# Reordering the first batch of a hypergraph residual-norm kernel: a third x tile in its own bank by operator halves, the fourth behind W1's first products, the second ReLU ahead of the last weight roundings

## The chip, the cores and the metric

One Trainium2 chip, all eight of its cores. The 128 graphs are split evenly, sixteen to a core; every core runs the same program on its share, and no core talks to another. The metric is the device time in microseconds of the slowest core, as the median of several executions.

## The reference

For each of 128 graphs with 128 nodes and 512 features, with H = (adj != 0) and w = the first row of adj:

```
Dn = 1 / (H @ w) where that is > 0, Be = 1 / (column sums of H)
conv(v, W, b) = Dn * (H @ (Be * (H^T @ (v @ W^T)))) + b
h   = layer_norm(relu(conv(x, W1, b1)), gamma, beta)      # 1024 hidden features
y   = conv(h, W2, b2) + x
out = (r - mean(r)) / sqrt(var(r) + 1e-5),  r = x + y     # over 512 features
```

All of it is float32.

## The kernel before, in words

**Tiling.** A core works through its graphs in four batches of four graphs (GB = 4). The operator Dn H Be H^T of each graph is a 128 x 128 matrix; its transpose lies in `gt`, one 128 x 128 block a graph. In a batch, x is aggregated first: for each of the four 128-feature tiles `dt`, four float32 matmuls of 128 columns (each is two rows of the profile, so "x8") put (operator times x) transposed into one PSUM bank of 512 columns (`aggregate_x`, L381; matmuls L396). ScalarE rounds the bank to `ath` (L667) and VectorE makes the residual `atl` = bank - `ath` (L951); the same is done to W1 (`w1h`, `w1l`) and W2 (`w2h`, `w2l`), so that each large product is three fast ones: high by high, low by high, high by low.

**Hidden tiles.** There are eight hidden tiles of 128 features, `ht` 0 to 7. Each takes 4 x 3 matmuls of 512 columns into one of three banks `p_main` (`hidden`, L415, matmuls L404, L405, L409) and waits before that for the bank: `r_ready` must have reached ht - 2, so tile ht needs the second reading of tile ht - 3. ScalarE's `relu` (L683) reads a bank twice, as `rh` (L686) and as `rr` (L691), and squares `rr` (L695). VectorE makes `rl` = `rr` - `rh` (L1191) and adds `rr` and the square into running sums. At the end of the first batch it adds the last tiles (LATE_ADD = 5) and reduces both sums by blocks (`sum_blocks`, L1020); TensorE's statistics matmul (L481) waits for that. It stands behind the fourth of eight steps of the second graph's W2 projection (FOLD_AT).

**The first batch** is written out by hand, since nothing is there yet to hide its start behind. The operator is made in halves of two graphs. TensorE does not wait for the scaled transpose `gt` at first: it aggregates x tiles 0 and 1 with the unscaled operator `g_sb` (`aggregate_first_x`, L350), tile 0 in halves into `p_at[0]` and `p_main[2]`, tile 1 into `p_at[1]`; VectorE scales the results by the denominators' row (`scale_first_at`, L902, semaphore `columns_scaled`: 1 and 2 for the halves of tile 0, 3 for tile 1) and makes `gt` by halves (`first_columns`, L892, semaphore `gt_ready`). Tiles 2 and 3 are aggregated with `gt` itself, tile 2 into `p_at[0]`, tile 3 into `p_at[1]`.

TensorE's order is in `first_hidden` (L433): tile 0, tile 1, tile 2; then hidden tiles 0 and 1 together, by x tile and by term, each a pair of matmuls (L448): `w1h` by `ath`, `w1h` by `atl`, `w1l` by `ath`. The fourth x tile is put behind the very first pair. Hidden tiles 2 to 7 follow.

**Other queues.** Every engine's order is a fixed program, and engines meet at semaphores. In the first batch ScalarE and VectorE also round the weights as they arrive. The first of W1's four slices comes in two halves (`split_first_w1`), behind x tile 0's residual on VectorE (L1135) and ahead of x tile 0's rounding on ScalarE (L708); slices 1 and 2 come before the first ReLU. W2's eight tiles and W1's last slice are put between the ReLUs: `split_w2_after` (L719, L1147) gives W2 tiles 0 and 1 to the place behind ReLU 0, with W1's slice 3 behind them, and W2 tile 2 to the place behind ReLU 2. VectorE does four products for W2 by beta (`add_beta`, L963) ahead of its first ReLU residual. SyncE issues all loads ahead, in the order x 0, x 1, W1's first half slice, x 2, the other half slice, x 3, W1 slice 1, the vectors, W1 slice 2, W2's first two pairs, W1 slice 3, the next adjacency.

Of the kernel before, what the change touches and what calls it, by code (L numbers as in the profile page):

```python
# [6 lines left out]
F32 = mybir.dt.float32  # L7
F32R = mybir.dt.float32r
ALU = mybir.AluOpType
# [3 lines left out]
P = 128  # L13
# [12 lines left out]
def adj_resnorm_kernel(nc, x, adjt, w1t, vectors, w2t, b2, out):  # L26
# [24 lines left out]
    with ExitStack() as ctx:  # L51
# [161 lines left out]

        BE_STEPS, DREC_STEPS, D_STEPS, VAR1_STEPS, SUM_STEPS = 2, 9, 10, 6, HT - 1

        def summed(b, ht):

            return SUM_STEPS * b + (ht + 1 if ht < 0 else max(ht, 1))
# [100 lines left out]
        def _(pe):  # L319
# [61 lines left out]
            def aggregate_x(b, dt):  # L381
                if b == 0:
                    pe.wait_ge(x_first_loaded[dt], 16)
                elif b > 0 and dt == 0:
                    pe.wait_ge(x_loaded[b % 2], 16 * x_loads(b))
                if b > 0:

                    pe.wait_ge(atl_ready, DT * b + dt - 1)
                elif dt >= 2:

                    pe.wait_ge(columns_scaled, dt)
                    pe.wait_ge(gt_ready, 2)
                for g in range(GB):
                    if dt == 0 and g % HALF == 0:
                        pe.wait_ge(gt_ready, 2 * b + g // HALF + 1)
                    last = pe.matmul(p_at[dt % 2][:, g * P:(g + 1) * P], x_ring[b % 2][:, dt, g],  # L396
                                     gt[:, g], start=True, stop=True)
                last.then_inc(at_done, 1)

# [15 lines left out]
            def hidden(b, ht):  # L415
# [8 lines left out]
                for dt in range(DT):  # L424
# [5 lines left out]
                        pe.wait_ge(atl_ready, DT * b + dt + 1)  # L430
                    next(terms)

            def first_hidden():  # L433

                first_row_of_denominators(0)
                aggregate_first_x(0, range(HALF)).then_inc(first_x_half_done, 1)
                first_row_of_denominators(1)
                pe.wait_ge(d_steps, D_STEPS - 1)
                aggregate_first_x(0, range(HALF, GB)).then_inc(at_done, 1)
                aggregate_first_x(1, range(GB)).then_inc(at_done, 1)  # L440
                aggregate_x(0, 2)
                for dt in range(DT):
                    pe.wait_ge(w1h_first_ready, dt // HALF + 1)
                    for ready, high, of_x in ((ath_ready, w1h, ath), (atl_ready, w1h, atl),
                                              (w1l_first_ready, w1l, ath)):
                        pe.wait_ge(ready, dt // HALF + 1 if ready is w1l_first_ready else dt + 1)
                        for ht in range(W1_TILES):
                            last = pe.matmul(p_main[ht][:], high[:, dt, ht * P:(ht + 1) * P], of_x[:, dt],  # L448
                                             start=dt == 0 and ready is ath_ready,
                                             stop=dt == DT - 1 and ready is w1l_first_ready)  # L450
                            if dt == DT - 1 and ready is w1l_first_ready:
                                last.then_inc(z_done, 1)
                        if dt == 0 and ready is ath_ready:
                            aggregate_x(0, DT - 1)

            def add_column_sums(ht):

# [144 lines left out]
        def _(act):  # L602
# [61 lines left out]

            def split_at(b, dt):
                act.wait_ge(at_done, DT * b + dt + 1)
                act.activation(ath[:, dt], p_at[dt % 2][:], ACT.Copy).then_inc(ath_ready, 1)  # L667

            def split_first_w1(half):
                act.wait_ge(w1_first_loaded[half], 16)  # L670
# [45 lines left out]
            act.wait_ge(consts_loaded, 16)  # L716


            split_w2_after = {0: (0, 1), 2: (2,), 3: (3,), 4: (4,), 5: (5,), 6: (6, 7)}  # L719

            def body(b, first, last_batch):
                for ht in range(HT):
# [11 lines left out]
                    if first:  # L734
                        for of_w2 in split_w2_after.get(ht, ()):
                            split_w2(of_w2)
                        if ht == 0:
                            split_w1(3)
                if not first and not last_batch:
                    copy_gt(b + 1)  # L740
# [58 lines left out]
        def _(dve):  # L799
# [88 lines left out]
            def first_columns(half):  # L888

                dve.wait_ge(first_rows_copied, half + 1)  # L890
                dve.wait_ge(first_s_copied, half + 1)
                dve.tensor_tensor(gt[:, halves[half]], s_and_d[half][:, :, :P], first_row[:, halves[half]], ALU.mult)\  # L892
                   .then_inc(gt_ready, 1)
# [54 lines left out]

            def split_at(b, dt):
                dve.wait_ge(ath_ready, DT * b + dt + 1)  # L950
                dve.tensor_tensor(atl[:, dt], p_at[dt % 2][:], ath[:, dt].bitcast(F32), ALU.subtract)\  # L951
                   .then_inc(atl_ready, 1)

            def split_gt(b):
# [175 lines left out]
            last_first_row_sums()  # L1130
            scale_first_at(0, halves[1])
            first_columns(1)
            scale_first_at(1, slice(0, GB))
            split_first_at(0)
            split_first_w1(0)  # L1135
            split_first_at(1)
            split_at(0, 2)
            split_first_w1(1)
# [5 lines left out]
                add_beta(ht)  # L1144


            split_w2_after = {0: (0, 1), 2: (2,), 3: (3,), 4: (4,), 5: (5,), 6: (6,), 7: (7,)}  # L1147


            residual_after = (3, 4)  # L1150
# [36 lines left out]
            def body(b, first, last_batch):  # L1187
                of_batch = pieces(b)
                for ht in range(HT):
# [13 lines left out]
                    if first:  # L1203
                        for of_w2 in split_w2_after.get(ht, ()):
                            split_w2(of_w2)
                        if ht == 0:
                            split_w1(3)
                    if ht == 2 and not last_batch:
                        edge_scales(b + 1)
# [162 lines left out]
```

## Time and profile before

| what | us |
| --- | --- |
| median of 3 runs (lowest, highest) | 228.6 (228.33, 228.89) |
| the profiled execution | 228.44 |
| its span, from the first to the last instruction of the slowest core | 226.9 |
| spans of the eight cores | 224.6 to 226.9 |
| TensorE busy in the span | 219.2 (97%) |
| VectorE, ScalarE, GpSimd busy | 176.5 (78%), 114.1 (50%), 23.5 (10%) |

The profile is one execution on the slowest core, core 0. Times within it count from the span's start. A line of a timeline gives start, duration, engine, source line, operation, the tile written and the tiles read, the shape, and how many instructions are merged; in brackets stands the idle time ahead and what ended it. Matmuls are pipelined, so that one's duration overlaps the next; what counts for TensorE is the distance from start to start. PE is TensorE, DVE VectorE, ACT ScalarE, POOL GpSimd, SP SyncE.

### The profile page before, as it was taken

To read this page: it belongs to the slowest core of one execution; us is meant where nothing else is said; L and a number is where in the kernel's file an instruction comes from. 1 tells how busy PE (TensorE), PEld (TensorE's weight loads), DVE (VectorE), ACT (ScalarE), POOL (GpSimd) and SP (SyncE) were. 2 spreads that over 40 slices of the span, in tenths; PEclk is the share of its full clock that TensorE was granted. 3 is DMA by queue.
4 is the path that set the end of the run, shared out by engine and by line. 5 is a ranking of instruction groups with operands and counts; after the bars stand their busy time and mean duration, and the time that the engine had idled before them with its cause. 6 is when DMAs were issued, how large, how long until landed. Compare 5 with 4: busy or idle time off the path is not lost.

```text
span 226.9 us, 3961 instructions; the slowest of 8 cores (224.6 to 226.9 us)
## 1 busy us (share of the span) xinstructions
PE 219.2 (97%) x1069; PEld 185.4 (82%) x1069; DVE 176.5 (78%) x406; ACT 114.1 (50%) x193; POOL 23.5 (10%) x41
## 2 busy tenths in 40 slices
PE   6999999999999999999999999999999999999991
PEld 5988788888888888888888888888888888888880
DVE  3499898798798799978675689958684679667883
ACT  2385979514514897803143796803142787601242
POOL 1000000001010220001022230001022130001032
PEclk9999999999999999999999999999999999999999
DMA  6899315000000004501400004000000004000013
GB/s 150 265 300 220 136 46 180 8 1 0 0 3 1 0 1 183 235 0 27 162 0 0 3 0 188 0 3 0 0 1 0 4 0 185 1 3 1 0 46 139
DMA packets 6533, 14.15 MB, mean 62 GB/s; under 512 B 624, under 2 KB 1136, under 8 KB 6128
## 3 DMA queue, kind: packets, MB, share of 16 engines
q1 hardware_dynamic: 6224, 13.65, 18.4%
q10 hardware_dynamic: 288, 0.26, 0.3%
q8 instruction: 9, 0.15, 0.3%
q14 instruction: 12, 0.10, 0.1%
HBM read 9.71 MB, written 4.19 MB: 61 GB/s over the span
## 4 chain that ended last, share of the span: by engine, by line
PE 90%; DVE 3%; issue 2%; DMA 2%; ACT 1%; POOL 0%; POOLq 0%; DVEq 0%; ACTq 0%
PE p_main L404 12%; PE p_main L405 12%; PE p_main L409 12%; PE p_main L558 9%; PE p_main L560 9%; PE p_main L559 9%; PE p_at L396 6%; PE p_main L448 2%; PE p_stat L559 2%; PE p_stat L558 2%; PE p_stat L560 2%; DMA adjt_sb<-adjt 2%; PE p_agg L511 1%; PE p_agg L509 1%; PE p_agg L508 1%
## 5 line engine op out<-in xcount | busy, mean ns | idle before, releaser
L404 PE MATMUL p_main<-ath,w1h 128*128 128x512 f32 x120 | 47.0, 392 | 0.0
L405 PE MATMUL p_main<-ath,w1l 128*128 128x512 f32 x120 | 46.7, 389 | 0.0
L409 PE MATMUL p_main<-atl,w1h 128*128 128x512 f32 x120 | 46.7, 389 | 0.0
L558 PE MATMUL p_main<-w2h,rh 128*128 128x512 f32 x96 | 38.0, 396 | 0.0
L560 PE MATMUL p_main<-w2h,rl 128*128 128x512 f32 x96 | 37.5, 390 | 0.0
L559 PE MATMUL p_main<-w2l,rh 128*128 128x512 f32 x96 | 37.4, 390 | 0.0
L775 ACT ACTIVATE yh<-centred,small 128x512 fp32r<-128x512 f32 x15 | 10.8, 723 | 49.7 <-DVE centred L1057 40.2
L1191 DVE TENSOR_TENSOR rl<-rr,rh 128x512 fp32r<-128x512 f32 x32 | 22.1, 690 | 10.1 <-ACT rr L691 10.1
L686 ACT ACTIVATE rh<-p_main,vectors_sb 128x512 fp32r<-128x512 f32 x32 | 21.8, 680 | 11.5 <-PE p_main L409 9.2
L404 PEld LDWEIGHTS p_main<-ath,w1h 128*128 128x128 f32 x120 | 22.5, 188 | 5.0 <-issue 0.4
L409 PEld LDWEIGHTS p_main<-atl,w1h 128*128 128x128 f32 x120 | 22.5, 188 | 4.7
L405 PEld LDWEIGHTS p_main<-ath,w1l 128*128 128x128 f32 x120 | 22.5, 188 | 4.6
L691 ACT ACTIVATE rr<-p_main,vectors_sb 128x512 f32<-128x512 f32 x32 | 21.7, 680 | 0.0
L695 ACT ACTIVATE rq<-rr 128x512 f32<-128x512 f32 x32 | 20.3, 633 | 2.9
L560 PEld LDWEIGHTS p_main<-w2h,rl 128*128 128x128 f32 x96 | 18.0, 188 | 3.8
L559 PEld LDWEIGHTS p_main<-w2l,rh 128*128 128x128 f32 x96 | 18.1, 188 | 3.6
L558 PEld LDWEIGHTS p_main<-w2h,rh 128*128 128x128 f32 x96 | 18.0, 188 | 3.5
L1310 POOL TENSOR_TENSOR small<-small,neghalf 128x1 f32<-128x1 f32 x15 | 9.7, 648 | 80.8 <-DVE small L1121 80.8
L1088 DVE SCALAR_TENSOR_TENSOR yl<-centred,small,yh 128x512 fp32r<-128x512 f32 x15 | 11.3, 751 | 7.0 <-ACT yh L775 6.0
L998 DVE TENSOR_TENSOR sums<-sums,rr 128x512 f32<-128x512 f32 x24 | 16.4, 684 | 0.0
L1007 DVE TENSOR_TENSOR sums<-sums,rq 128x512 f32<-128x512 f32 x24 | 16.3, 679 | 0.0
L1324 POOL TENSOR_TENSOR small<-small,neghalf 128x4 f32<-128x4 f32 x4 | 4.4, 1109 | 114.6 <-DVE small L1044 114.6
(188 smaller groups left out, 367.3 us busy)
## 6 DMA issues: line engine op xcount, KB each, us to landing
x_sb<-x SPq DMA_DIRECT2D x3, 1024.0 KB, 6.5
out<-t_sb SPq DMA_DIRECT2D x3, 1024.0 KB, 4.5
x_sb<-x SPq DMA_DIRECT2D x4, 256.0 KB, 5.0
resid<-w1t SPq DMA_DIRECT2D x2, 512.0 KB, 10.9
x_sb<-w2t SPq DMA_DIRECT2D x2, 512.0 KB, 11.9
t_sb<-w2t SPq DMA_DIRECT2D x2, 512.0 KB, 7.4
adjt_sb<-adjt SPq DMA_DIRECT2D x3, 256.0 KB, 5.3
out<-t_sb SPq DMA_DIRECT2D x3, 256.0 KB, 2.5
```

What stands on the lines that cost most here:

```text
L404: pe.matmul(p_main[ht % MAIN][:], w1h[:, dt, cols], ath[:, dt], start=dt == 0, stop=False)
L405: pe.matmul(p_main[ht % MAIN][:], w1l[:, dt, cols], ath[:, dt], start=False, stop=False)
L409: last = pe.matmul(p_main[ht % MAIN][:], w1h[:, dt, cols], atl[:, dt], start=False, stop=dt == DT - 1)
L558: pe.matmul(acc, rh[:, ht, rows], w2h[:, ht, piece.cols], start=ht == 0, stop=False)
L559: pe.matmul(acc, rh[:, ht, rows], w2l[:, ht, piece.cols], start=False, stop=False)
L560: last = pe.matmul(acc, rl[:, ht, rows], w2h[:, ht, piece.cols], start=False, stop=ht == HT - 1)
L686: act.activation(rh[:, ht], p_main[ht % MAIN][:], ACT.Relu, bias=bias).then_inc(rh_ready, 1)
L691: act.activation(rr[:, ht % RS], p_main[ht % MAIN][:], ACT.Relu, bias=bias).then_inc(r_ready, 1)
L695: act.activation(rq[:, ht % RS], rr[:, ht % RS], ACT.Square).then_inc(q_ready, 1)
L998: dve.tensor_tensor(sums[:, 0], sums[:, 0], rr[:, ht % RS], ALU.add).then_inc(sum_steps, 1)
L1007: dve.tensor_tensor(sums[:, 1], sums[:, 1], rq[:, ht % RS], ALU.add).then_inc(sumsq_steps, 1)
L1191: dve.tensor_tensor(rl[:, ht], rr[:, ht % RS], rh[:, ht].bitcast(F32), ALU.subtract)\
```

## The change

Four things, all in the first batch:

- x tile 2 is aggregated into `p_agg`, a bank otherwise unused at that time, so that it no longer waits for `columns_scaled`; and it waits for `gt` by halves, ahead of graph 0 and ahead of graph 2.
- x tile 3 goes behind the second pair of W1 products, not the first, and that second pair is now `w1l` by `ath` of x tile 0. The rest of the 24 products are written out; in x tile 1 the order is `ath`, `w1l`, `atl`, and in x tile 3 `w1l` comes last as before.
- On VectorE the residual of W1's first half slice goes ahead of the scaling of x tile 1.
- W2's tiles 0 and 1 and W1's slice 3 are rounded behind ReLU 1, not ReLU 0, on ScalarE and on VectorE.

```diff
+        def at_acc(b, dt):
+            return p_agg if (b, dt) == (0, 2) else p_at[dt % 2]
...
                     pe.wait_ge(atl_ready, DT * b + dt - 1)
-                elif dt >= 2:
-
-                    pe.wait_ge(columns_scaled, dt)
-                    pe.wait_ge(gt_ready, 2)
+                elif dt == 3:
+
+                    pe.wait_ge(columns_scaled, 3)
                 for g in range(GB):
-                    if dt == 0 and g % HALF == 0:
+                    if dt == (0 if b > 0 else 2) and g % HALF == 0:
                         pe.wait_ge(gt_ready, 2 * b + g // HALF + 1)
-                    last = pe.matmul(p_at[dt % 2][:, g * P:(g + 1) * P], x_ring[b % 2][:, dt, g],
+                    last = pe.matmul(at_acc(b, dt)[:, g * P:(g + 1) * P], x_ring[b % 2][:, dt, g],
                                      gt[:, g], start=True, stop=True)
...
+            def first_term(high, of_x, dt, start=False, stop=False):
+                for ht in range(W1_TILES):
+                    last = pe.matmul(p_main[ht][:], high[:, dt, ht * P:(ht + 1) * P], of_x[:, dt], start=start, stop=stop)
+                    if stop:
+                        last.then_inc(z_done, 1)
...
                 aggregate_x(0, 2)
-                for dt in range(DT):
-                    pe.wait_ge(w1h_first_ready, dt // HALF + 1)
-                    for ready, high, of_x in ((ath_ready, w1h, ath), (atl_ready, w1h, atl),
-                                              (w1l_first_ready, w1l, ath)):
...
-                        if dt == 0 and ready is ath_ready:
-                            aggregate_x(0, DT - 1)
+                pe.wait_ge(w1h_first_ready, 1)
+                pe.wait_ge(ath_ready, 1)
+                first_term(w1h, ath, 0, start=True)
+                pe.wait_ge(w1l_first_ready, 1)
+                first_term(w1l, ath, 0)
+                aggregate_x(0, 3)
+                pe.wait_ge(atl_ready, 1)
+                first_term(w1h, atl, 0)
+                pe.wait_ge(ath_ready, 2)
+                first_term(w1h, ath, 1)
+                first_term(w1l, ath, 1)
+                pe.wait_ge(atl_ready, 2)
+                first_term(w1h, atl, 1)
...
+                pe.wait_ge(ath_ready, 4)
+                first_term(w1h, ath, 3)
+                pe.wait_ge(atl_ready, 4)
+                first_term(w1h, atl, 3)
+                first_term(w1l, ath, 3, stop=True)
...
-            split_w2_after = {0: (0, 1), 2: (2,), 3: (3,), 4: (4,), 5: (5,), 6: (6, 7)}
+            split_w2_after = {1: (0, 1), 2: (2,), 3: (3,), 4: (4,), 5: (5,), 6: (6, 7)}
...
-                        if ht == 0:
+                        if ht == 1:
                             split_w1(3)
...
             first_columns(1)
+            split_first_w1(0)
             scale_first_at(1, slice(0, GB))
             split_first_at(0)
-            split_first_w1(0)
             split_first_at(1)
```

ScalarE's and VectorE's `split_at` read `at_acc(b, dt)`, and VectorE's `split_w2_after` and `split_w1(3)` change as ScalarE's do.

## Rows read from the trace of the kernel before

**Rows 1.** The cores: span and granted TensorE clock

```profile
core 0: 226.9 us, clock 0.998
```

**Rows 2.** The page of core 0, part 4: shares of the chain

```profile
PE 90%; DVE 3%; issue 2%; DMA 2%; ACT 1%; POOL 0%; POOLq 0%; DVEq 0%; ACTq 0%
```

**Rows 3.** Timeline, core 0, TensorE, head of the first batch

```profile
11.37 1.06 PE L355 MATMUL p_at<-g_sb,x_sb 128*128 128x128 f32 x8
12.60 1.13 PE L396 MATMUL p_at<-gt,x_sb 128*128 128x128 f32 x8 [0.18 <-DVE gt L892]
13.49 0.71 PE L448 MATMUL p_main<-ath,w1h 128*128 128x512 f32 x2
14.04 1.05 PE L396 MATMUL p_at<-gt,x_sb 128*128 128x128 f32 x8
...
19.93 0.39 PE L404 MATMUL p_main<-ath,w1h 128*128 128x512 f32 x1
```

**Rows 4.** Timeline, core 0, VectorE, the same stretch

```profile
11.70 0.42 DVE L902 TENSOR_TENSOR sums<-p_main,centred 128x256 f32<-128x256 f32 x1 [0.17 <-PE p_main L355]
12.04 0.41 DVE L892 TENSOR_TENSOR gt<-p_stat,centred 128x256 f32<-128x256 f32 x1
12.53 0.69 DVE L902 TENSOR_TENSOR sums<-p_at,centred 128x512 f32<-128x512 f32 x1
...
13.74 0.69 DVE L940 TENSOR_TENSOR w1l<-t_sb,w1h 128x512 fp32r<-128x512 f32 x1
```

**Rows 5.** Timeline, core 0, ScalarE, the same stretch

```profile
11.43 0.62 ACT L672 ACTIVATE w1h<-t_sb 128x512 fp32r<-128x512 f32 x1
12.22 0.63 ACT L663 ACTIVATE ath<-sums 128x512 fp32r<-128x512 f32 x1 [0.17 <-DVE sums L902]
```

**Rows 6.** Chain of waits, core 0: start, length, what

```profile
15.09 5.00 PE p_main L448 x22
```

**Rows 7.** Timeline, core 7, TensorE, the same matmuls

```profile
10.91 1.13 PE L396 MATMUL p_at<-gt,x_sb 128*128 128x128 f32 x8 [0.28 <-DVE gt L892]
```

**Rows 8.** Timeline, core 0, TensorE, fourth to fifth hidden tile

```profile
25.14 0.39 PE L409 MATMUL p_main<-atl,w1h 128*128 128x512 f32 x1
25.53 0.47 PE L404 MATMUL p_main<-ath,w1h 128*128 128x512 f32 x1
25.84 0.39 PE L405 MATMUL p_main<-ath,w1l 128*128 128x512 f32 x1
```

**Rows 9.** Timeline, core 0, ScalarE, first ReLUs and the roundings

```profile
19.96 0.69 ACT L686 ACTIVATE rh<-p_main,vectors_sb 128x512 fp32r<-128x512 f32 x1 [2.28 <-PE p_main L448]
...
21.86 1.32 ACT L681 ACTIVATE w2h<-x_sb,vectors_sb 128x512 fp32r<-128x512 f32 x2
...
24.04 0.67 ACT L686 ACTIVATE rh<-p_main,vectors_sb 128x512 fp32r<-128x512 f32 x1
24.61 0.67 ACT L691 ACTIVATE rr<-p_main,vectors_sb 128x512 f32<-128x512 f32 x1
...
26.48 0.68 ACT L691 ACTIVATE rr<-p_main,vectors_sb 128x512 f32<-128x512 f32 x1
```

**Rows 10.** Timeline, core 0, TensorE, the first batch's statistics

```profile
49.01 0.39 PE L560 MATMUL p_main<-w2h,rl 128*128 128x512 f32 x1
49.24 0.32 PE L481 MATMUL p_agg<-block_sums,fold 128*128 128x32 f32 x2
```

**Rows 11.** Timeline, core 0, VectorE, end of the sums

```profile
48.32 0.71 DVE L1023 TRANSPOSE_TENSOR_REDUCE block_sums<-sums 128x16 f32<-128x512 f32 x1
```

**Rows 12.** Timeline, core 0, VectorE, behind the beta products

```profile
19.70 2.47 DVE L970 SCALAR_TENSOR_TENSOR wbb<-x_sb,vectors_sb,wbb 128x512 f32<-128x512 f32 x3
...
24.24 1.23 DVE L946 TENSOR_TENSOR w1l<-resid,w1h 128x1024 fp32r<-128x1024 f32 x1
...
27.27 0.69 DVE L1191 TENSOR_TENSOR rl<-rr,rh 128x512 fp32r<-128x512 f32 x1 [0.59 <-ACT rr L691]
```

**Rows 13.** DMA, core 0, load issued at 6.9 us: KB, us to landing

```profile
x_sb<-w2t SPq DMA_DIRECT2D x1, 512.0 KB, 12.5
```

More of the change, by code:

```diff
@@ L441, in first_hidden @@
                 aggregate_x(0, 2)
-                for dt in range(DT):
-                    pe.wait_ge(w1h_first_ready, dt // HALF + 1)
-                    for ready, high, of_x in ((ath_ready, w1h, ath), (atl_ready, w1h, atl),
-                                              (w1l_first_ready, w1l, ath)):
[L446 to L452, printed above, removed]
-                        if dt == 0 and ready is ath_ready:
-                            aggregate_x(0, DT - 1)
+                pe.wait_ge(w1h_first_ready, 1)
[11 more added lines that the diff above has]
+                first_term(w1h, atl, 1)
+                pe.wait_ge(w1h_first_ready, 2)
+                pe.wait_ge(ath_ready, 3)
+                first_term(w1h, ath, 2)
+                pe.wait_ge(atl_ready, 3)
+                first_term(w1h, atl, 2)
+                pe.wait_ge(w1l_first_ready, 2)
+                first_term(w1l, ath, 2)
+                pe.wait_ge(ath_ready, 4)
[3 more added lines that the diff above has]
+                first_term(w1l, ath, 3, stop=True)
             def add_column_sums(ht):
@@ L666, in split_at @@
                 act.wait_ge(at_done, DT * b + dt + 1)
-                act.activation(ath[:, dt], p_at[dt % 2][:], ACT.Copy).then_inc(ath_ready, 1)
+                act.activation(ath[:, dt], at_acc(b, dt)[:], ACT.Copy).then_inc(ath_ready, 1)
             def split_first_w1(half):
@@ L950, in split_at @@
                 dve.wait_ge(ath_ready, DT * b + dt + 1)
-                dve.tensor_tensor(atl[:, dt], p_at[dt % 2][:], ath[:, dt].bitcast(F32), ALU.subtract)\
+                dve.tensor_tensor(atl[:, dt], at_acc(b, dt)[:], ath[:, dt].bitcast(F32), ALU.subtract)\
                    .then_inc(atl_ready, 1)
@@ L1144, in _ @@
                 add_beta(ht)
-            split_w2_after = {0: (0, 1), 2: (2,), 3: (3,), 4: (4,), 5: (5,), 6: (6,), 7: (7,)}
+            split_w2_after = {1: (0, 1), 2: (2,), 3: (3,), 4: (4,), 5: (5,), 6: (6,), 7: (7,)}
             residual_after = (3, 4)
@@ L1205, in body @@
                             split_w2(of_w2)
-                        if ht == 0:
+                        if ht == 1:
                             split_w1(3)
```

## The prediction

> **What bounds the kernel now.** I read the cores first, then the shares of the chain of waits, then the timelines of the first batch. The cores say that core 0 is the slowest, with a span of 226.9 us and a mean granted clock of 0.998 [rows 1]; of its levels 1.2 and 2.4 GHz TensorE therefore has the upper one nearly throughout. The shares say that 90% of the chain is TensorE [rows 2]. So a cut counts where it starts TensorE earlier or removes one of its waits, and only as far as no later wait takes it back. The edited stretch lies wholly in the first batch, and two TensorE waits stand in it.
>
> The first is ahead of the third x tile. The eight matmuls of the second tile start at 11.37, the eight of the third only at 12.60, and the row names VectorE's `gt` [rows 3]. That product runs from 12.04 to 12.45 [rows 4]; 0.15 us later TensorE starts. Eight such matmuls take 0.89 us from start to start behind a wait (12.60 to 13.49), and a group that didn't wait is 0.08 shorter (1.05 against 1.13) [rows 3]. TensorE's queue was thus free at 11.37 + 0.81 to 0.89, which is 12.18 to 12.26. Core 7 has the same wait, 0.28 against 0.18 [rows 7].
>
> The second is ahead of hidden tile 4, the fifth of eight. Matmuls of 512 columns follow one another at 5.00 / 22 = 0.227 us [rows 6]. Between 25.14 and 25.53 there are 0.39, and between 25.53 and 25.84 another 0.31 [rows 8]. So 0.16 + 0.08 = 0.24 us are lost. ScalarE reads each tile twice (the ReLU `rh` and its copy `rr`), then squares. The wait is for the end of tile 1's second reading, at 24.61 + 0.67 = 25.28 [rows 9].
>
> **The head, part by part.** No matmul is added or taken away, and no other queue's issue is moved; SyncE's and GpSimd's programs stay. The third tile now waits for the operator by halves. Its first half goes behind the second tile at 12.18 to 12.26 and takes half of 0.81 to 0.89. Its second half could start at 12.60 by the operator (12.45 + 0.15), and finds the queue free at 12.59 to 12.70, so neither end leaves a wait to speak of. The group ends at 13.00 to 13.14 where it ended at 13.49: a gain of 0.35 to 0.49, of which I take 0.40.
>
> The bank of its own is worth nothing here. The products that free the old bank end at 11.70 + 0.42 = 12.12 [rows 4], before the queue gets there. The Trainium skill ("Perfetto Trace Analysis", Optimizing Tensor Performance) says that independent matmul groups should rotate through different PSUM banks, so that emptying one overlaps the next group's matmuls. By that rule the bank would carry the gain; by the rows the halves carry it, and the bank 0.00. The sum is 0.40 either way, but an experiment can part them.
>
> The fourth x tile moves behind W1's second product. It is not later in time: 13.07 (the middle of 13.00 to 13.14) plus 0.55 for the first pair (13.49 to 14.04 [rows 3]) plus 2 x 0.227 for the second is 14.07, against 14.04 before. For that, `w1l` of the first W1 slice must come earlier. VectorE now takes it at 12.38 (behind a half-width product the next starts 0.34 later, as 11.70 to 12.04 [rows 4]). This adds a wait on `w1h` to VectorE's queue, but `w1h` is done at 11.43 + 0.62 = 12.05 [rows 5], so nothing waits. The product ends at 13.07, half a microsecond before it is read. Behind it stand the scaling of the second tile and all residuals of the tiles. Full-width products start (13.74 - 12.53) / 2 = 0.60 apart, so the scaling, formerly at 12.53, now runs from 12.98 to 13.67 [rows 4]. TensorE needs that at 14.07, so 0.25 us are left after 0.15 for the signal. ScalarE's rounding of the first tile is done at 12.22 + 0.63 = 12.85 [rows 5], ahead of 13.07. The residual of the second tile waits for its rounding, which follows the scaling, until about 14.5; it ends at 15.1 and is read at 16.2, and the inputs behind it follow at 0.60 against TensorE's 0.454 or more a pair, three of which lie between residuals. The 24 products are only reordered, and their inputs stay ahead, so hidden tile 2, which started at 19.93 [rows 3], starts at T = 19.53.
>
> **The ReLUs.** ScalarE's second ReLU now follows the first at once. In the trace what follows the first one's square starts at 21.86, that is 1.90 after the first ReLU at 19.96 [rows 9]. The second reading ends 24.61 + 0.67 - 24.04 = 1.24 after the first one's start [rows 9]. Tile 1's thus ends at about T + 0.03 + 1.90 + 1.24 = 22.70 instead of 25.28, and hidden tile 4 is due at T + 24 x 0.227 = 24.98. The wait of 0.24 goes away. Next in line is tile 5: it needs tile 2's second reading. The moved work (two W2 roundings and one W1 rounding, 24.04 - 21.86 = 2.18) is only exchanged with tile 1's ReLU, so tile 2's keeps its distance of 26.48 + 0.68 - 19.93 = 7.23 from T and ends at 26.76; tile 5 is due at 27.70. W1's last `w1l` ends some 1.4 us later than its 25.47 [rows 12], at 26.9 (rival (c) works it out), and tile 6 needs it at 30.4. These are covered.
>
> **What gives a part back.** From the third ReLU on, ScalarE and VectorE have the same work in the same order, started from T, so this chain is 0.40 earlier, while TensorE is 0.64 earlier. They meet at the first batch's statistics, a matmul behind VectorE's last block sum. Before, that sum ended at 48.32 + 0.71 = 49.03 [rows 11] and TensorE issued at 49.24 without a gap (0.23 after 49.01) [rows 10]. Now TensorE arrives at 48.60, the sum ends at 48.63 and is seen 0.15 later, at 48.78. That wait is 0.18. Whether a restart costs 0.08 more there is not shown (bounds 0 and 0.08, the latter from hidden tile 4 [rows 8]); I take 0.03, since this matmul is short and of another kind. Sum: 0.40 + 0.24 - 0.18 - 0.03 = 0.43 us. From there to the end all engines are shifted alike.
>
> The profiled execution took 228.44 us for its span of 226.9; with 0.43 off it would be 228.0. It stands 0.16 under the median of 228.6, and from the median I get **228.2 us**. The runs shown spread by 0.3 us to either side at most; about 0.3% (0.69 us) is what a measurement of this kernel can tell from no change, and 0.43 is 0.19%.
>
> **The rivals.** (a) The statistics don't take anything back, and all of 0.64 stays: 227.95. For it: the order between the last sum and the statistics has 0.06 us of play (0.21 against a signal of 0.15), and more if the signal is quicker. Against it: VectorE's chain is full. (b) The gain doesn't arrive: 228.6. It would be so if the second tile's scaling, now behind `w1l`, held the fourth x tile 0.4 us beyond its 0.25 of slack, or if the slowest core's end were set by its transfers. Against it: the rows leave slack at each step. (c) Slower: VectorE is late for W1's last slice. Its four beta products need W2's second load, and they stand ahead of the first residual of a ReLU. They end at 19.70 + 2.47 = 22.17 [rows 12]. Then come five products (two residuals of ReLUs, a sum, two residuals of W2) at 0.60 to 0.66 each, so that W1's last residual could start at 25.1 to 25.5. Its `w1h` lets it start 0.20 after tile 2's first reading does (24.24 against 24.04), so at T + 26.48 - 0.57 - 19.93 + 0.20 = T + 6.18 = 25.71. It takes about 1.15, which brings VectorE to T + 7.33, just where tile 2's second reading lets it go on (27.27 - 19.93 = 7.34). Before, there was 0.59 of idle time ahead of that [rows 12]; now 0.2 to 0.6 is left, all ahead of W1's residual. Beyond it each microsecond moves the sums, and the statistics with them. To end 0.69 slower, the beta products have to end 0.4 + 0.43 + 0.69 = 1.5 later: 229.3. The load was issued at 6.9 and landed 12.5 later, at 19.4 [rows 13], and the third product, at about 20.4, first needs it. It would have to land 2.5 us later, which is possible only with a much slower queue. That the change doesn't do what it says (the halves are of no use, since the second half of `gt` is what is late) is part of (b): without the head's 0.40 all of the chain behind it stays where it was, and the statistics take back the 0.24, too.
>
> **How the numbers follow.** The forecast has 0.64, (a) 0.14, (b) 0.17, (c) 0.05. The forecast's own bounds (0.35 to 0.49, restart 0 to 0.08) give 228.1 to 228.3, and the spread of a median of few runs adds 0.3. So the range reaches from 227.7, which is (a) with that spread, to 228.75, which is (b) with half of it; it leaves out (c). Faster by over 0.3% means below 227.91: a sixth of the forecast, half of (a) and a tenth of (b) give 0.11 + 0.07 + 0.02, which I round up to 0.22, since core 7's wait was longer than core 0's. Slower takes (c) and nothing else: 0.05. Within 0.3%: 0.73.
>
> **What would show it.** Right: the third tile's matmuls directly behind the second's with no wait on `gt`; hidden tile 2 at 19.5 if the operator is as early; ReLU 1 directly behind ReLU 0; 0.227 between hidden tiles 3 and 4; a new TensorE gap of about 0.2 us ahead of the statistics matmul at about 48.8; and no difference behind it. Wrong: a wait ahead of the fourth x tile on VectorE's scaling; a wait ahead of hidden tile 5 or 6; VectorE's W1 residual starting well after its `w1h`; a gap at the statistics far from 0.2 us; or a tail that eats the shift.

## The result, and the profile after

| what | before | changed |
| --- | --- | --- |
| median of 13 runs each, us | 228.6 | 227.81 |
| lowest to highest, us | 227.95 to 229.61 | 227.01 to 228.24 |
| ratio, 95% interval | | 0.9956 [0.9937, 0.9975] |
| the profiled execution, us | 228.44 | 227.96 |
| its span, spans of the cores | 226.9, 224.6 to 226.9 | 226.4, 224.0 to 226.4 |

One run of the changed kernel was disturbed, with one half of the chip at a lower clock (258.5 us), and is left out, as such runs are everywhere below. By this measurement the change gained 0.44%, about 1.0 us (0.6 to 1.4), where I had forecast 0.43 us. TensorE's waits went and came back where the prediction said, though on seven of the eight cores of this profile more came back at the statistics than it had. The size of this first measurement the engines don't explain, and three more measurements of the same two kernels came out smaller (below).

The view of the cores, changed kernel (span, mean granted TensorE clock). Cores 0, 6 and 7 are the ones read here:

```profile
core 0: 224.7 us, clock 0.998
...
core 6: 226.4 us, clock 0.993
core 7: 225.5 us, clock 0.991
```

The timeline of TensorE on core 0, head of the first batch, against [rows 3]:

```profile
9.04 1.06 PE L358 MATMUL p_at<-g_sb,x_sb 128*128 128x128 f32 x8
9.93 1.12 PE L398 MATMUL p_agg<-gt,x_sb 128*128 128x128 f32 x8
10.81 0.70 PE L437 MATMUL p_main<-ath,w1h 128*128 128x512 f32 x2
11.35 0.63 PE L437 MATMUL p_main<-ath,w1l 128*128 128x512 f32 x2
11.82 1.05 PE L398 MATMUL p_at<-gt,x_sb 128*128 128x128 f32 x8
12.63 0.70 PE L437 MATMUL p_main<-atl,w1h 128*128 128x512 f32 x2
...
17.29 0.39 PE L406 MATMUL p_main<-ath,w1h 128*128 128x512 f32 x1
```

The third x tile now starts 0.89 after the second, which is the queue's own pace, where it took 1.23 on core 0 of the profile before, and 1.32 to 1.35 on 22 of the 24 cores in the three profiles of that kernel; no `gt` is named. The second pair is `w1l`, and the fourth x tile stands behind it. (All times here are 2.2 to 2.7 us earlier than in [rows 3], since this core's operator started at 4.76 and not at 5.37, and was faster; distances are what compares.)

VectorE on the same core, against [rows 4], with W1's residual L960 moved ahead of the scaling of x tile 1:

```profile
9.48 0.41 DVE L922 TENSOR_TENSOR sums<-p_main,centred 128x256 f32<-128x256 f32 x1
9.81 0.41 DVE L912 TENSOR_TENSOR gt<-p_stat,centred 128x256 f32<-128x256 f32 x1
10.15 0.68 DVE L960 TENSOR_TENSOR w1l<-t_sb,w1h 128x512 fp32r<-128x512 f32 x1
10.74 0.68 DVE L922 TENSOR_TENSOR sums<-p_at,centred 128x512 f32<-128x512 f32 x1
...
20.67 1.28 DVE L1211 TENSOR_TENSOR rl<-rr,rh 128x512 fp32r<-128x512 f32 x2
```

The scaling starts 0.59 later than it would have and ends at 11.42, 0.40 ahead of the fourth x tile at 11.82. The last row is the first ReLU residual; it becomes important below.

ScalarE on the same core, against [rows 9]: the second ReLU (19.22) directly behind the first, then the roundings, then the third:

```profile
17.32 0.69 ACT L706 ACTIVATE rh<-p_main,vectors_sb 128x512 fp32r<-128x512 f32 x1 [0.87 <-PE p_main L437]
...
19.22 0.67 ACT L706 ACTIVATE rh<-p_main,vectors_sb 128x512 fp32r<-128x512 f32 x1
...
21.10 1.32 ACT L701 ACTIVATE w2h<-x_sb,vectors_sb 128x512 fp32r<-128x512 f32 x2
22.33 1.04 ACT L697 ACTIVATE w1h<-resid 128x1024 fp32r<-128x1024 f32 x1
23.27 0.67 ACT L706 ACTIVATE rh<-p_main,vectors_sb 128x512 fp32r<-128x512 f32 x1
```

And the statistics matmul (L501), against [rows 10]. First core 7, whose loads were on time, TensorE:

```profile
46.35 0.39 PE L580 MATMUL p_main<-w2h,rl 128*128 128x512 f32 x1
46.78 0.38 PE L501 MATMUL p_agg<-block_sums,fold 128*128 128x32 f32 x2
47.00 0.48 PE L578 MATMUL p_main<-w2h,rh 128*128 128x512 f32 x1
```

Then core 0, TensorE:

```profile
46.18 0.39 PE L580 MATMUL p_main<-w2h,rl 128*128 128x512 f32 x1
46.84 0.38 PE L501 MATMUL p_agg<-block_sums,fold 128*128 128x32 f32 x2 [0.27 <-DVE block_sums L1043]
47.05 0.48 PE L578 MATMUL p_main<-w2h,rh 128*128 128x512 f32 x1
```

The free pace between such rows is 0.23. Core 7 loses 0.43 - 0.23 = 0.20 there, the wait of 0.18 that the prediction wanted, and its restart costs up to 0.08 more (0.22 from the short matmul to the next, against 0.13 in the rows of the later statistics below and 0.14 to 0.18 in the profile before, where it doesn't wait). Core 0 loses 0.43 instead.

**A ruler for the cores.** A single core's span mixes when its operator starts, what the first batch does, and how long its last output stores take. So I read three marks from every core's timeline: a, the first operator matmul; T, the start of hidden tile 2; e, the last aggregation matmul. T - a holds the head, e - T all behind it. Median of the eight cores of a profile, in us:

| kernel | T - a | e - T | e - a |
| --- | --- | --- | --- |
| before (the profile above; two repeats) | 13.30; 13.24, 13.04 | 201.26; 201.30, 201.25 | 214.56; 214.69, 214.38 |
| changed (the profile; three repeats) | 12.77; 12.98, 12.73, 12.71 | 201.60; 201.31, 201.63, 201.36 | 214.38; 214.35, 214.38, 214.17 |

### The profile page after: what moved, and what is told of

The parts are those of the page before. It is cut to its first block, busy times and chain, and to the rows that moved or that the text cites. A ratio compares the mean times of both kernels' runs of the same rounds, so it can differ in the third digit from the quotient of the medians.

```text
span 226.4 us, 3956 instructions; the slowest of 8 cores (224.0 to 226.4 us)
## 1 busy us (share of the span) xinstructions
PE 217.1 (96%) x1069; PEld 183.1 (81%) x1069; DVE 176.3 (78%) x406; ACT 114.1 (50%) x193; POOL 23.5 (10%) x41
## 4 chain that ended last, share of the span: by engine, by line
PE 83%; issue 4%; DVE 4%; DMA 3%; ACT 3%; SPq 1%; POOL 0%; POOLq 0%; DVEq 0%; ACTq 0%
PE p_main L406 12%; PE p_main L407 12%; PE p_main L411 12%; PE p_main L578 8%; PE p_main L580 8%; PE p_main L579 8%; PE p_at L398 5%; DMA x_sb<-x 3%; PE p_main L437 2%; PE p_stat L578 2%; PE p_stat L580 2%; PE p_stat L579 2%; PE p_agg L531 1%; PE p_agg L528 1%; PE p_agg L529 1%
## 5 line engine op out<-in xcount | busy, mean ns | idle before, releaser
L406 PE MATMUL p_main<-ath,w1h 128*128 128x512 f32 x120 | 47.0, 391 | 0.0
L406 PEld LDWEIGHTS p_main<-ath,w1h 128*128 128x128 f32 x120 | 22.5, 188 | 4.6
```

The costliest lines, as they stand in the source:

```text
L406: pe.matmul(p_main[ht % MAIN][:], w1h[:, dt, cols], ath[:, dt], start=dt == 0, stop=False)
```

## The experiments

They ran in four sessions on four different chips, each against the kernel before on the same chip. "Before" there had medians of 228.36 to 228.5. A ratio's interval is about 0.002 to either side, which is 0.45 us, so most parts of this change can't be told apart by time. Their times are given, and what each part does is read from the traces. "On time" below is said of a core whose weights had landed before an engine asked for them, "late" of the others.

**Repeats.** Both kernels as they are.

> No edit: the kernel before, built again. Ratio 1.000 within 0.2%. The stretch from the first operator matmul to the last aggregation matmul is read on every core. In the first trace it was 214.3 to 214.7 us on six cores and 215.7 to 215.8 on cores 0 and 2, whose operator matmuls began at 5.25 and 5.37. Theory A (the first profile was an unlucky draw, such late cores are rare) expects all or nearly all eight cores at 214.3 to 214.7 here. Theory B (the kernel before pays this often, and the change takes it away) expects late cores again, near 215.8.

> No edit: the changed kernel, built again. Ratio about 0.996. Both theories expect hidden tile 2 at 12.4 to 13.1 us behind the first operator matmul on cores that begin before 4.9 (before: 13.0 to 13.4) and the statistics matmul 29.3 to 29.9 behind hidden tile 2 (before 29.3). Theory A expects that a core that begins its operator after 5.2, if there is one, takes 1.3 us more to hidden tile 2, as before; theory B that it takes no more than the others.

> The changed kernel again, for the size of the gain and as neighbour of the three above. First measured 0.9956, then 0.9990. Theory A (head 0.45 on cores with loads on time, nothing on the others, ReLU order nothing): ratio 0.998 to 0.9985. Rival (the first measurement's size): 0.996.

> The changed kernel once more. Over the sessions so far its mean core is 0.42 us shorter than the kernel before's, while the median times gave 0.79, 0.37 and 0.42. Theory A (0.4 in the mean core, and a session's draw decides the rest): ratio 0.997 to 0.999. Rival (the first size is the true one): 0.9956.

> The kernel before once more: 1.000 within 0.2%, the mean core at 225.7 to 225.9 us. Its distance to the neighbouring run of the changed kernel is the gain: theory A 0.3 to 0.5 us in the mean core, rival 0.8 or more.

Before against itself: 1.0012 [0.9991, 1.0032] and 0.9998 [0.9976, 1.002]. The changed kernel: 0.9990 [0.9976, 1.0004], 0.9987 [0.997, 1.0005] and 0.9980 [0.9958, 1.0001]. In means of runs these are -0.28, -0.42 and -0.31 us, where the first measurement had -0.94 (each with a standard error of 0.13 to 0.18). Weighted together the four give -0.45 with a standard error of 0.08; without the first, -0.33 with 0.09. The sum of 0.43 is near both; the first session's 0.94 doesn't repeat, and the ratio of about 0.996 that I expected of the first repeat was a miss.

One repeat of before showed what its other profiles hide. Core 1, the slowest core of that execution, ScalarE:

```profile
22.00 1.06 ACT L677 ACTIVATE w1h<-resid 128x1024 fp32r<-128x1024 f32 x1 [1.03 <-DMA resid<-w1t]
22.96 0.67 ACT L686 ACTIVATE rh<-p_main,vectors_sb 128x512 fp32r<-128x512 f32 x1
```

and TensorE of that core:

```profile
22.92 0.39 PE L409 MATMUL p_main<-atl,w1h 128*128 128x512 f32 x1
24.46 0.47 PE L404 MATMUL p_main<-ath,w1h 128*128 128x512 f32 x1 [1.15 <-ACT rr L691]
```

W1's last load landed late, ScalarE waited for it with ReLU 1 queued behind, and hidden tile 4 lost 24.46 - 22.92 - 0.23 = 1.31 us. In the new order ReLU 1 is ahead of that wait. None of the 32 cores in the changed kernel's four profiles has a gap at tile 4. Of the 24 cores of before's three, each has one: 22 of 0.15 to 0.18, one of 0.27, this one of 1.31.

**The head alone.** The changed kernel with the old order of ReLUs:

```diff
-            split_w2_after = {1: (0, 1), 2: (2,), ...}
+            split_w2_after = {0: (0, 1), 2: (2,), ...}
...
-                        if ht == 1:
+                        if ht == 0:
                             split_w1(3)
```

> The changed kernel with W2's tiles 0 and 1 and W1's slice 3 rounded behind the first ReLU again. Theory A (head and ReLUs are worth 0.40 and 0.24, and the statistics take all of the 0.24 back, on cores with late loads more than that): hidden tile 2 0.4 to 0.5 earlier, the 0.24 us wait ahead of hidden tile 4 back, no wait at the statistics, so from hidden tile 2 to the statistics 29.3 us and in all 0.1 to 0.4 us faster than the changed kernel: ratio to before 0.997 to 0.998. Rival (the ReLUs carry the gain): ratio 1.000 to 0.999, and the whole stretch 0.3 us or more longer than with the change.

1.0001 [0.9979, 1.0023], where 0.997 to 0.998 was expected: the time shows no gain. In the marks T - a is 12.91 and e - T 201.38, e - a 214.30, so the head's gain is there without the other half of the change. The wait at hidden tile 4 is 0.34 here (0.26 and the restart's 0.08) instead of 0.24 on six of the eight cores, though ScalarE's second reading ends at the same distance from T (5.36); why TensorE resumed 0.1 later is open. On the other two (cores 1 and 7), where W1's last rounding started 0.06 and 0.22 later, it is 0.41 and 0.57. At the statistics no gap is left.

**The ReLUs alone.** The kernel before with those two lines as the change has them, on both engines:

> The kernel before with only the second ReLU ahead of W2's and W1's last roundings. Theory A: hidden tile 2 where it was (13.0 to 13.4 behind the first operator matmul), no wait ahead of hidden tile 4, a wait of 0.2 to 0.6 us at the statistics, so 29.3 to 29.9 from hidden tile 2 to the statistics; ratio 1.000 to 1.002. Rival (the ReLUs carry the gain): ratio 0.997 or less and 29.1 us from hidden tile 2 to the statistics.

1.0006 [0.9982, 1.0029]. TensorE of core 0, around hidden tile 4 (23.14) and the statistics (L481):

```profile
22.92 0.39 PE L409 MATMUL p_main<-atl,w1h 128*128 128x512 f32 x1
23.14 0.39 PE L404 MATMUL p_main<-ath,w1h 128*128 128x512 f32 x1
23.37 0.39 PE L405 MATMUL p_main<-ath,w1l 128*128 128x512 f32 x1
...
46.52 0.39 PE L560 MATMUL p_main<-w2h,rl 128*128 128x512 f32 x1
46.94 0.38 PE L481 MATMUL p_agg<-block_sums,fold 128*128 128x32 f32 x2
47.16 0.47 PE L558 MATMUL p_main<-w2h,rh 128*128 128x512 f32 x1
```

The pace of 0.23 goes through tile 4, and 0.42 - 0.23 = 0.19 comes back at the statistics. T - a is 13.23 and e - T 201.29: on its own, where all loads are on time, the new order moves the wait and gains nothing. (On core 3, which was late, e - T is 201.89.)

**The bank alone.** The changed kernel with x tile 2 back in `p_at[0]`:

```diff
         def at_acc(b, dt):
-            return p_agg if (b, dt) == (0, 2) else p_at[dt % 2]
+            return p_at[dt % 2]
...
-                elif dt == 3:
+                elif dt >= 2:
...
-                    pe.wait_ge(columns_scaled, 3)
+                    pe.wait_ge(columns_scaled, (1, 3)[dt - 2])
```

> The changed kernel with x tile 2 back in p_at[0], waiting for columns_scaled 1 (the only half of tile 0 that lies in that bank); the operator's halves stay. My step in the prediction (the bank is worth 0.00, the halves carry the head): hidden tile 2 at 12.4 to 13.1 behind the first operator matmul as with the change, same ratio within 0.1%. Rival (the bank of its own carries it): 0.3 us or more later, with a TensorE wait on VectorE's scaled columns ahead of x tile 2.

0.9961 [0.9941, 0.9982]. T - a is 12.94, inside the change's own 12.71 to 12.98. TensorE of core 0:

```profile
9.00 1.06 PE L358 MATMUL p_at<-g_sb,x_sb 128*128 128x128 f32 x8
9.89 1.11 PE L398 MATMUL p_at<-gt,x_sb 128*128 128x128 f32 x8
```

No wait stands ahead of the third tile in the old bank either, and the distance is 0.89 or 0.90 on all eight cores, as in the change. The halves carry the head's gain and the bank nothing. (This kernel waits for the first half of `columns_scaled` only, where the kernel before waited for both. That is enough: the other half of x tile 0 lies in `p_main[2]`. What the bank would be worth against the wait for both halves was not run.) In that same session the change itself had 0.9987, and the mean of the runs here is 0.31 us below it (standard error 0.15), with the same path in the traces: so much two measurements can differ.

**The statistics later.** The changed kernel with the statistics matmul one, then two steps further back in the second graph's projection:

```diff
-        T_AT, FOLD_AT, ... = (2, 6), (1, 3), ...
+        T_AT, FOLD_AT, ... = (2, 6), (1, 4), ...
```

> The changed kernel with the first batch's statistics matmul one step (0.68 us) later, FOLD_AT (1, 4). Theory A (VectorE's queue, unbroken from W1's slice 2 to the last block sum, sets the statistics: 30.28 us behind the start of that residual; the ReLU order gives its 0.24 back there, and cores with late loads lose more): the wait goes on every core whose residual starts earlier than 0.5 us before hidden tile 2. From hidden tile 2 to the last aggregation 201.0 us, where the changed kernel has 201.26 to 202.0 and the one before 201.26; 0.3 to 0.5 us faster than the changed kernel in the mean of the cores, ratio to before 0.995 to 0.997. Rival (something behind the statistics is due soon, and the wait only moves there): still 201.26 or more, ratio as with the change.

> The same with the statistics two steps later (1.36 us), FOLD_AT (1, 5). Theory A: 201.0 us from hidden tile 2 to the last aggregation on nearly every core, late loads too; equal to one step later or up to 0.1 us better. Rival: the first norm behind the statistics (its small VectorE steps, then the centring that yh waits for) becomes the new wait, and it is 0.3 us or more slower than one step later.

0.9952 [0.993, 0.9975] and 0.9954 [0.9936, 0.9972]. TensorE of core 0 in the first:

```profile
47.24 0.39 PE L580 MATMUL p_main<-w2h,rl 128*128 128x512 f32 x1
47.47 0.30 PE L501 MATMUL p_agg<-block_sums,fold 128*128 128x32 f32 x2
47.60 0.48 PE L578 MATMUL p_main<-w2h,rh 128*128 128x512 f32 x1
```

The gap is gone (0.23 ahead of the statistics, 0.13 behind), and e - T is 200.99 to 201.09 on six cores, where the change had 201.23 at best. Two cores kept a loss: 201.74 on core 5 and 202.11 on core 4. On core 5 it stands ahead of hidden tile 7 (L406 here), behind the next batch's edge matmuls (L373). TensorE, and then ScalarE:

```profile
31.96 0.61 PE L373 MATMUL p_stat<-beht_w,ht_sb 128*128 128x130 f32 x4
32.99 0.47 PE L406 MATMUL p_main<-ath,w1h 128*128 128x512 f32 x1 [0.42 <-ACT rr L711]
```

```profile
30.38 0.70 ACT L636 ACTIVATE beht_w<-ht_sb,small 128x128 f32<-128x128 f32 x2 [2.00 <-DVE small L831]
```

That reading `rr` was late because ScalarE had waited 2.00 for the edge scales, which stand in VectorE's queue behind the late residuals. With the statistics one step further back, nearly every core was expected at 201.0; e - T is 201.02 in the median, but 202.21 on core 0 and 201.70 on core 6. So this loss has nothing to do with where the statistics are.

**The statistics later, without the change, and with the head alone.** The same value (1, 5) in the kernel before, and in the head-only kernel.

> The kernel before with the statistics two steps later and nothing else. Theory A: nothing on cores with loads on time (201.24 to 201.26 us from hidden tile 2 to the last aggregation, since the statistics waited for nothing before), a gain only on cores whose W1 slice 2 residual starts less than 1.0 us before hidden tile 2: ratio 0.999 to 1.000. Rival (the later statistics alone are what is gained): 201.0 and ratio 0.996.

> Head and later statistics (two steps) without the ReLU order. Theory A: the wait of 0.24 us ahead of hidden tile 4 is back and nothing stands at the statistics: 201.24 us from hidden tile 2 to the last aggregation where the ReLU order with the later statistics has 201.0, on cores with loads on time; where W2's or W1's last loads are late, more, since ScalarE's second ReLU stands behind them. Ratio 0.997 to 0.998. Rival (the ReLU order is worth nothing at all): 201.0.

0.9992 [0.997, 1.0015] and 0.9979 [0.9962, 0.9997]; e - T 201.29 and 201.44. Before has no wait at the statistics, so moving them gives nothing. The head alone keeps its 0.34 at hidden tile 4 on most cores, and cores 0 and 7 lost 1.2 and 1.0 there, to W1's last load, as core 1 of the repeat above did. Beside the change with the same later statistics (201.02), its 201.44 is what the old order of ReLUs costs: here, with nothing to take it back, the new order is worth 0.4.

**The beta products later.** The last kernel of the statistics, with two of the four beta products behind the fourth ReLU's:

```diff
-            for ht in range(HT // 2):
+            for ht in range(HT // 4):
                 add_beta(ht)
...
+                        if ht == 3:
+                            add_beta(2)
+                            add_beta(3)
```

> The changed kernel with the statistics two steps later and the last two of VectorE's four early beta products behind ReLU tile 3's work, so that 1.3 us go out of VectorE's queue ahead of the next batch's edge scales. Theory A (what is left on cores with a late W1 slice 2 is VectorE's queue, which now stalls hidden tile 7 by way of the edge scales): 201.0 us from hidden tile 2 to the last aggregation on cores whose residual starts as late as 0.3 us behind hidden tile 2, where two steps alone had 201.7 and 202.2. Ratio 0.994 to 0.996. Rival (those cores wait for their loads elsewhere): still 201.7 or more there.

> The changed kernel with the statistics two steps later and two beta products later, again: 201.0 us from hidden tile 2 to the last aggregation on every core. If the session's draw decides the rest, the mean core is 0.7 us shorter than that of the kernel before, and the ratio 0.995 to 0.997.

0.9965 [0.9946, 0.9983] (0.994 to 0.996 was expected) and, in the last session, 0.9954 [0.9934, 0.9975]. Beside it in that session the change had 0.9980 [0.9958, 1.0001]; the difference of means is 0.78 us (standard error 0.18). e - T is 201.00 to 201.04 on all sixteen cores of the two profiles, late loads or not, and the median of e - a is 213.83 and 213.72. VectorE of core 0:

```profile
18.48 0.49 DVE L986 TENSOR_SCALAR wbb<-x_sb,vectors_sb 128x512 f32<-128x512 f32 x1 [0.51 <-DMA x_sb<-w2t]
19.07 0.75 DVE L990 SCALAR_TENSOR_TENSOR wbb<-x_sb,vectors_sb,wbb 128x512 f32<-128x512 f32 x1
19.74 0.68 DVE L1211 TENSOR_TENSOR rl<-rr,rh 128x512 fp32r<-128x512 f32 x1
```

The load was late by 0.51, and the first ReLU residual started at 19.74 all the same, 2.20 behind this core's T of 17.54. In that session this version was faster than both kernels. The beta products moved without the statistics were not run.

**More warming.** That version with eight instead of seven products ahead of the operator (`keep_warm(8)`), for a start that is sometimes late (last section):

> The same with eight warming products in front in place of seven. On six of the 80 cores profiled so far the operator began late (5.11 to 5.37 us) and hidden tile 2 came 14.0 to 14.6 us behind it, 1.3 more than elsewhere. If one more product closes the gap ahead of the operator, no core takes more than 13.5; its price is up to 0.4 us on cores that begin at 4.59 now. Theory A says nothing of the sum; 0.993 to 0.997.

0.9964 [0.9945, 0.9984]: no difference that time can show. None of its eight cores had the slow head, but one profile is not enough to say that the products did it; inconclusive.

## Why the prediction was right or wrong, step by step

**The head: right.** 0.40 was wanted (0.35 to 0.49). T - a fell from a median of 13.30 to 12.77, by 0.53; taking all three medians of before and all four after, from a mean of 13.19 to 12.80, by 0.39. The third tile follows at 0.89 instead of 1.23 on core 0, and instead of 1.33 on most cores of before, which is 0.44 less. The bank was worth 0.00 (0.89 to the third tile with the old one and with the new one). So the Trainium skill's advice to rotate independent groups through PSUM banks ("Perfetto Trace Analysis", Optimizing Tensor Performance) was followed by the change, and no row here shows a gain from it: what the old bank had to wait for was over before TensorE came.

**The fourth x tile: right.** It found the scaling ready by 0.40; less the 0.15 for the signal that is the slack of 0.25 that was wanted.

What was left out is a landing. On core 6, TensorE:

```profile
10.30 1.13 PE L398 MATMUL p_agg<-gt,x_sb 128*128 128x128 f32 x8 [0.54 <-DMA x_sb<-x]
```

The third x tile's own load ended last. The wait on `gt` used to cover that load; on this core, the slowest of the profiled execution, the gain went into it (T - a 13.05). In the changed kernel's four profiles 27 of 32 cores have 0.89 or 0.90 there, and five have 0.98 to 1.59.

**The ReLUs and the statistics: right on the cores whose loads are on time.** The wait of 0.24 at tile 4 went away (no gap on 32 cores), 0.20 came back at the statistics (0.18 wanted), and 0.04 to 0.08 at the restart (I had taken 0.03, and 0.08 as the bound). e - T was 201.26 in the median and is 201.23 to 201.32 on such cores: this half is an exchange, worth 0.00 where the sum had 0.03. The ReLUs alone show the same exchange, and the statistics moved back show that the wait is the statistics' and nothing else: e - T fell to 201.00.

**Rival (c): its mechanism exists, at a smaller size.** The prediction gave VectorE 0.2 to 0.6 us between the beta products and the point from which they set the sums. That slack was right for core 0 of [rows 12], and core 0 was the wrong core to read it on. Let r be the start of the first ReLU residual behind the beta products, 22.08 on that core: r - T is 2.15 there, 2.14 and 2.15 on two others, and 2.39 to 2.99 on the other five. r doesn't move when T does, so the head's gain comes on top. On cores on time it is VectorE's own queue that sets r, without a wait for a load: from the second half of `gt` to r it takes 10.04 on core 5 of before and 10.12 on core 7 of the changed kernel, while TensorE's T comes 0.45 sooner behind the same `gt` (7.90 before, 7.45 now). VectorE, core 5 of before (T 18.17):

```profile
10.27 0.41 DVE L892 TENSOR_TENSOR gt<-p_stat,centred 128x256 f32<-128x256 f32 x1
...
20.31 0.69 DVE L1191 TENSOR_TENSOR rl<-rr,rh 128x512 fp32r<-128x512 f32 x1
```

and core 7 of the changed kernel (T 17.54):

```profile
10.09 0.41 DVE L912 TENSOR_TENSOR gt<-p_stat,centred 128x256 f32<-128x256 f32 x1
...
20.21 1.30 DVE L1211 TENSOR_TENSOR rl<-rr,rh 128x512 fp32r<-128x512 f32 x2
```

On late cores the landings of W1's slice 2 (by way of its `w1h`) and of W2's first tiles push r further out. The table shows the rule, from the timelines:

| core | r - T | statistics - T | statistics - r | lost at the statistics |
| --- | --- | --- | --- | --- |
| changed, 7 | 2.67 | 29.24 | 26.57 | 0.20 |
| changed, 2 | 3.28 | 29.45 | 26.17 | 0.35 |
| changed, 0 | 3.38 | 29.55 | 26.17 | 0.43 |
| changed, 6 | 3.55 | 29.71 | 26.16 | 0.44 |
| changed, 4 | 3.74 | 29.90 | 26.16 | 0.44 |
| before, repeat, 6 | 3.99 | 30.16 | 26.17 | 0.44 |

Up to r - T = 29.24 - 26.17 = 3.07 the statistics come at T + 29.24; beyond it they come at r + 26.17, in either kernel. (One core of before is an exception, the one that lost 1.31 at hidden tile 4.) What is beyond 0.44 is lost at hidden tile 7 instead: its first matmul comes 0.36 or 0.37 behind the edge matmuls on the other cores of that profile, and 0.51, 0.68 and 0.69 on cores 6, 3 and 4. The longest such delay in the changed kernel's profiles is r - T = 4.82, with e - T at 203.02. In the changed kernel's four profiles 18 of 32 cores are beyond 3.07, 7 of them in the first; in before's three, 3 of 24. So part of the head's gain is lost on the cores whose weights land late, and that is not in the sum. In the mean of all profiled cores (24 of before, 32 of the changed kernel) T - a fell by 0.52 and e - T rose by 0.22, which leaves 0.30. Moving two beta products from ahead of r, together with the later statistics, took this loss away on every core.

**An exposure removed: not priced.** The prediction found that W1's last rounding "is only exchanged" with ReLU 1. It did not see that its load can be late, with ReLU 1 behind it: 1.31 us on one core of a repeat, 1.2 and 1.0 on two of the head with later statistics. These are three of the 48 cores profiled with the old order of ReLUs; none of the 88 with the new order has a gap there. It is rare, but the metric takes the slowest core, and the core with 1.31 was the slowest of its execution.

**The size, and the step that failed.** In the mean core the repeats of the changed kernel have 225.45, 225.45 and 225.35 against 225.70, 225.74 and 225.72 of before beside them: 0.25, 0.29 and 0.37 less. The slowest core of an execution is 0.25, 0.41 and 0.27 earlier. So the sum of 0.43 is a little large for the repeats, as the loss on late cores would have it. In the sum that loss is the mis-sized term: 0.18 and 0.03 were given back at the statistics and "from there to the end all engines are shifted alike"; the marks show 0.22 more given back in the mean core. But it makes the gain smaller, and so it can't be why the result came out larger.

The step that failed against the result is the one from the sum to the chances. It gave 0.73 to a result within 0.3% of before, and the measured ratio of 0.9956 lies beyond that. It took three runs that spread by 0.3 us to either side as the spread of this kernel; thirteen runs spread by 1.7 in all. And it took one core of one execution as the kernel; in that execution T - a ranges from 13.02 to 14.56 over the eight cores, and core 0 has the longest. With four measurements of the same two kernels at -0.94, -0.28, -0.42 and -0.31 us, "faster by over 0.3%" was a matter of the session as much as of the change: only the first is beyond it.

**What stays open.** Where the first session's further 0.6 us comes from. In its runs the changed kernel had a mean of 227.70, and 228.12 in the three repeats, 0.42 less (standard error 0.14); before had 228.64, and 228.45 in the later sessions, 0.19 more (0.15). So about two thirds of the excess is the changed kernel's own shorter runs, which the exposure that it removes from the kernel before can't make. Chance, that chip, how often loads were late, and the length of the tails (last section) are all left; only one execution of each kernel has a trace in that session, and no experiment here can call up late loads or long tails.

## What to carry to other kernels

Read a slack on every core, not on the slowest: landings differ by core, and neither they nor a full VectorE queue move when TensorE gets faster, so a gain at the head eats the slack behind them. When a wait is removed by reordering one engine, look for the place where the engines next meet, and move that meeting too; here the second half of the change paid only together with later statistics (e - T 201.0 instead of 201.26), and on the late cores with later beta products as well. Where one measurement's spread is as large as the effect, compare marks inside the traces, and repeat before believing the size.

## What the runs showed of the hardware

Some cores have a slow head. On core 0 of before, TensorE, groups of four matmuls of 128 columns:

```profile
5.37 1.19 PE L331 MATMUL p_main<-beht_w,ht_sb 128*128 128x128 f32 x4 [0.57 <-DVE beht_w L865]
6.42 1.20 PE L338 MATMUL p_prep<-beht_w,ht_sb 128*128 128x130 f32 x4
...
8.28 1.06 PE L346 MATMUL p_main<-ident,small 128*128 128x128 f32 x4
9.13 1.06 PE L355 MATMUL p_at<-g_sb,x_sb 128*128 128x128 f32 x4
```

and on core 0 of the changed kernel, where no wait is ahead of the first:

```profile
4.76 0.91 PE L334 MATMUL p_main<-beht_w,ht_sb 128*128 128x128 f32 x4
5.81 0.69 PE L341 MATMUL p_prep<-beht_w,ht_sb 128*128 128x130 f32 x4
6.38 0.69 PE L341 MATMUL p_stat<-beht_w,ht_sb 128*128 128x130 f32 x4
6.90 0.61 PE L349 MATMUL p_main<-ident,small 128*128 128x128 f32 x4
```

From 8.28 to 9.13 a group takes 0.85 us from start to start in the first; the same group takes 0.45 in the second (6.90 to 7.35), and the groups of 130 columns 0.52 and 0.57. The granted clock is 1.00 in both stretches by the profile, the upper of the two levels, so the record doesn't explain the slower pace. It occurs in either kernel behind an idle time of 0.32 to 0.57 ahead of the operator, and costs that core 1.0 to 1.4 us against its neighbours in T - a. Six of the 136 cores profiled had it, with T - a of 13.98 to 14.56 and a start of the operator between 5.11 and 5.37, the slowest core of the profile of before among them. (The expectation of the kernel with more warming counts six of the first 80; by these marks they are five.) Not every core that started late had it: core 1 of the ReLUs alone started at 5.27, behind an idle time of 0.48, and took 12.96. So what makes it is open.

The second thing is the tail: from the last aggregation matmul to the end of the span is 5.5 to 5.8 us on some cores of every profile, and up to 6.2 to 7.8 on others, and differs from one profile to the next on the same core. In the changed kernel's first profile it picks the slowest core (core 6: 7.01, core 0: 5.81), and its range is larger than anything that the change moves.
